# Graph network of four residual layers: a pipeline of stages over one set of tiles, and four lanes with own tiles and banks

**Profiler page.** One profiled execution on the slowest core, in us unless ns is written; L12 is line 12 of the kernel. 1 busy time (PEld: TensorE's weight loads), 2 busy tenths in 40 slices (PEclk: granted clock), 3 DMA queues, 4 the chain that ended last, 5 costly groups with the idle time before them and its releaser, 6 DMA issues.

```text
span 701.3 us, 15429 instructions
## 1 busy us (share of the span) xinstructions
PE 671.1 (96%) x4948; PEld 645.0 (92%) x4948; DVE 609.2 (87%) x1840; ACT 491.8 (70%) x1062; POOL 345.9 (49%) x648
## 2 busy tenths in 40 slices
PE   6788999999999999999999999999999999999975
PEld 5677999999999999999999999999999999999965
DVE  6668999999999999999999999999999999987542
ACT  4456787777777877777778787777777877776541
POOL 2325545655455456554554565545545655445220
PEclk9999999999999999999999999999999999999996
DMA  8010111110011111100111111101111100000000
GB/s 262 31 31 30 33 46 46 46 45 34 11 45 45 45 45 45 45 32 13 45 45 45 45 45 45 38 7 45 45 45 45 45 15 15 15 7 10 16 20 26
DMA packets 29030, 27.94 MB, mean 40 GB/s; under 512 B 2256, under 2 KB 28752, under 8 KB 29008
## 3 DMA queue, kind: packets, MB, share of 16 engines
q1 hardware_dynamic: 29008, 27.67, 12.2%
HBM read 19.27 MB, written 8.39 MB: 39 GB/s over the span
## 4 chain that ended last, share of the span: by engine, by line
PE 89%; DVE 1%; POOL 1%; ACT 1%; issue 0%; ACTq 0%; POOLq 0%
PE ps_l L286 36%; PE ps_l1b L297 15%; PE ps_u L286 13%; PE ps_l1b L286 12%; PE ps_ex L297 7%; PE ps_l L267 2%; PE ps_adj L267 2%; PE ps_s L310 1%; PE ps_adj L275 1%; ACT x L472 0%; POOL rstd L966 0%; POOL rstd L977 0%; DVE sup_lo L653 0%; POOL res L959 0%; DVE stats L659 0%
## 5 line engine op out<-in xcount | busy, mean ns | idle before, releaser
L959 POOL TENSOR_TENSOR res<-agg,x 128x512 f32<-128x512 f32 x32 | 51.8, 1619 | 203.7 <-ACT agg L604 203.7
L472 ACT ACTIVATE x<-res,shift,rstd 128x256 f32<-128x256 f32 x256 | 136.2, 591 | 14.8 <-POOL shift L968 11.7
L659 DVE BATCH_NORM_STATS2 stats<-res 128x6 f32<-128x256 f32 x256 | 95.7, 416 | 2.5 <-POOL res L959 1.1
L297 PE MATMUL ps_ex<-eT_full,x_in 128*128 128x256 f32 x256 | 60.5, 379 | 0.1
L297 PE MATMUL ps_l1b<-w_raw,h1T_full 128*128 128x256 f32 x256 | 60.6, 379 | 0.0
L297 PE MATMUL ps_l1b<-w_raw,h2T_full 128*128 128x256 f32 x256 | 60.5, 379 | 0.0
L952 POOL TENSOR_TENSOR x_b<-x,b_rows 128x512 f32<-128x512 f32 x32 | 45.1, 1411 | 21.7 <-ACT x L472 21.7
L803 DVE SCALAR_TENSOR_TENSOR link_terms<-adj_in,eye 128x256 f32<-128x256 f32 x64 | 55.2, 901 | 0.0
L653 DVE TENSOR_TENSOR sup_lo<-ps_l1b,sup_hi 128x512 fp32r<-128x512 f32 x64 | 44.1, 689 | 10.3 <-ACT sup_hi L467 10.3
L467 ACT ACTIVATE a1T_hi<-ps_l 128x512 fp32r<-128x512 f32 x32 | 19.1, 598 | 47.1 <-PE ps_l L286 47.1
L297 PEld LDWEIGHTS ps_ex<-eT_full,x_in 128*128 128x128 f32 x256 | 46.2, 190 | 5.2 <-issue 0.2
(11 more groups left out here) (149 smaller groups left out, 2735.1 us busy)
## 6 DMA issues: line engine op xcount, KB each, us to landing
x_in<-in_x_dram SPq DMA_DIRECT2D x32, 256.0 KB, 2.7
adj_in<-in_adj_dram SPq DMA_DIRECT2D x32, 256.0 KB, 3.0
out_dram<-x SPq DMA_DIRECT2D x32, 256.0 KB, 3.0
w_raw<-in_L_gnn_W_dram SPq DMA_DIRECT2D x3, 256.0 KB, 6.1
wc_raw<-in_L_gnn_W_dram SPq DMA_DIRECT2D x1, 512.0 KB, 5.6
w_raw<-in_L_gnn_w_dram SPq DMA_DIRECT2D x1, 256.0 KB, 2.9
wg_raw<-in_L_gnn_W_dram SPq DMA_DIRECT2D x1, 256.0 KB, 6.6
b_rows<-in_L_gnn_b_dram SPq DMA_DIRECT2D x2, 128.0 KB, 5.2
```

The source lines that it names most:

```text
L297: mm = pe.matmul(dst[:, rt, :], left[:, ct, rt * P:(rt + 1) * P], right[:, ct, :], start=(ct == 0), stop=(ct == NT - 1), skip_group_check= ...
L472: ins = act.activation(dst[:, rt, :], res[n][:, rt, :], ACT.Identity, bias=shift[n][:, rt:rt + 1], scale=rstd[n][:, rt:rt + 1])
L659: ins = dve.bn_stats(stats[n][:, rt, :], res[n][:, rt, :])
L959: pool.tensor_tensor(res[2][:], agg[:], x2[slot % 2][:], ALU.add).then_inc(res_ok[2], 1)
```

**Timings so far.**

- median of 3 runs: 704.06 us (703.23 to 706.83)
- profiled execution: 703.12 us, span 701.3 us
- TensorE (PE) busy: 671.1 us, 96%
- VectorE (DVE) busy: 609.2 us, 87%
- ScalarE (ACT) busy: 491.8 us, 70%
- GpSimd (POOL) busy: 345.9 us, 49%
- chain that ended last: PE 89%, DVE 1%, POOL 1%, ACT 1%
- DMA queue of loads and stores: 12.2% of 16 engines' span

**Computes.**

```python
def L0(x, A_shape, w, a):
    y = x @ w
    s = y @ a
    A = s[..., :, None] + s[..., None, :]
    A = jnp.tanh(A / 8.0) * 8.0
    A = jnp.where(A >= 0, A, 0.1 * A)
    A = jnp.exp(A) * A_shape
    A = A / jnp.sum(A, axis=-1, keepdims=True)
    A = A * jnp.sum(A_shape, axis=-1, keepdims=True)
    return A @ x @ w
def L1(x, adj, W1, b1, W2, b2, W3, b3):      # layer(x, W, b) = adj @ (x @ W) + b
    x = relu(layer(x, W1, b1))
    x = relu(layer(x, W2, b2))
    return layer(x, W3, b3)
def L2(x, adj, W, b):                        # norm = dinv * max(adj != 0, eye) * dinv
    return jnp.tanh(norm @ (x @ W) + b)
def L3(x, adj, W):
    deg = jnp.sum(adj, axis=-1, keepdims=True)
    agg = adj @ x / jnp.maximum(deg, 1e-6)
    return relu(jnp.concatenate([x, agg], axis=2) @ W.T)

x = layernorm(x + L0(x, adj, w, a))
x = layernorm(x + L1(x, adj, W1, b1, W2, b2, W3, b3))
x = layernorm(x + L2(x, adj, W, b))
x = layernorm(x + L3(x, adj, W))
```

**Patch.** The lanes take the place of the steps. Lane k works on graphs k, k+4, k+8 and so on, and has own tiles and two own PSUM banks, even and odd, which its products use in turn; tiles are reused within the lane (half for all split operands, xn for x1 to x3, agg, hT). Every operation has a stage number on its engine, a group of four graphs is 160 slots long, and the operation of lane k is issued at slot START[k] + stage, with starts 0, 20, 40, 60. The numbers are read modulo 160, so a graph reaches into the next group. Most waits that guarded a shared tile against the graph before are gone; a few against the lane's graph before stay. The statistics and the aggregation of a normalization now stand next to each other on VectorE. The keep_warm calls inside the loop and at the end are gone, the one ahead of the loop stays.

The diff, cut; for ScalarE, VectorE and GpSimd a part of the calls with their stage numbers stands for all:

```diff
-RING = 4
+LANES = 4
+SLOTS = 160
+START = (0, 20, 40, 60)
...
+        half = [split(f"half{k}") for k in range(LANES)]
+        z = [split(f"z{k}") for k in range(LANES)]
+        hT = lanes("hT", [NT, N])
+        res = lanes("res", [NT, F])
+        xn = lanes("xn", [NT, F])
+        x1_b3 = lanes("x1_b3", [NT, F])
+        agg = lanes("agg", [NT, F])
+        x4 = lanes("x4", [NT, F])
...
+        even = [ctx.enter_context(nc.psum_tensor(f"even{k}", [P, NT, F], F32)) for k in range(LANES)]
+        odd = [ctx.enter_context(nc.psum_tensor(f"odd{k}", [P, NT, F], F32)) for k in range(LANES)]
...
         def steps(eng, step):
 
-            for k in range(RING):
-                step(k, 0, k)
-            with eng.Fori(1, QUADS) as q:
-                for k in range(RING):
-                    step(q * RING + k, q, k)
-            for k in range(RING):
-                step(G + k, QUADS, k)
-
-        def live(g):
-
-            return not isinstance(g, int) or 0 <= g < G
+
+            for q in (0, 1):
+                for s in range(SLOTS):
+                    step(q, s)
+            with eng.Fori(2, QUADS) as q:
+                for s in range(SLOTS):
+                    step(q, s)
+            for s in range(SLOTS):
+                step(QUADS, s)
+
+        def due(q, s, stage):
+
+
+            for k in range(LANES):
+                lag, at = divmod(START[k] + stage, SLOTS)
+                quad = q - lag
+                if at == s and (not isinstance(quad, int) or 0 <= quad < QUADS):
+                    yield k, quad, quad * LANES + k
...
+            def step(q, s):
+                for k, quad, g in due(q, s, 36):
+                    if not first_quad(quad):
+                        pe.wait_ge(res_ok[3], g + 1 - LANES)
+                    elif k == LANES - 1:
+                        pe.wait_ge(w_lo["wc"], 2)
+                    pe.wait_ge(s_ok, g + 1)
+                    spread(odd[k][:, 0, :], s_col[k], s_mm)
+                for k, quad, g in due(q, s, 46):
+                    if not first_quad(quad):
+                        pe.wait_ge(v_ok, g + 1 - LANES)
+                    elif k == LANES - 1:
+                        pe.wait_ge(w_lo["wc"], 2)
+                    pe.wait_ge(adj_loaded[k], 16 * quad + 16)
+                    turn(even[k], adj_in[k], adjT_mm)
+                for k, quad, g in due(q, s, 46):
+                    if first(g):
+                        turn_wc()
+                for k, quad, g in due(q, s, 55):
+                    pe.wait_ge(x_loaded[k], 16 * quad + 16)
+                    pe.wait_ge(e_full, g + 1)
+                    product_f32(odd[k], x_in[k], eT[k], ExT_mm)
+                for k, quad, g in due(q, s, 64):
+                    if first(g):
+                        pe.wait_ge(w_lo["w0"], 1)
+                    pe.wait_ge(ExT_lo, g + 1)
+                    product(even[k], half[k], W0, l0_mm)
+                for k, quad, g in due(q, s, 82):
+                    pe.wait_ge(x1_lo, g + 1)
+                    pe.wait_ge(adj_lo, g + 1)
+                    product(odd[k], half[k], adjT[k], a1T_mm)
+                for k, quad, g in due(q, s, 85):
+                    if first(g):
+                        pe.wait_ge(w_lo["w1"], 1)
+                    pe.wait_ge(a1T_lo, g + 1)
+                    product(even[k], W1, half[k], h1_mm)
+                for k, quad, g in due(q, s, 93):
+                    if first(g):
+                        pe.wait_ge(w_in["w2"], 16)
+                    pe.wait_ge(h1_full, g + 1)
+                    product_f32(odd[k], hT[k], raws["w2"], sup2_mm)
+                for k, quad, g in due(q, s, 97):
+                    pe.wait_ge(sup2_lo, g + 1)
+                    product(even[k], half[k], adjT[k], h2_mm)
+                for k, quad, g in due(q, s, 103):
+                    if first(g):
+                        pe.wait_ge(w_in["w3"], 16)
                     pe.wait_ge(h2_full, g + 1)
+                    product_f32(odd[k], hT[k], raws["w3"], sup3_mm)
+                for k, quad, g in due(q, s, 109):
                     pe.wait_ge(sup3_lo, g + 1)
+                    product(even[k], adjT[k], half[k], o3_mm)
+                for k, quad, g in due(q, s, 123):
                     pe.wait_ge(msg_lo, g + 1)
                     pe.wait_ge(link_ok, g + 1)
+                    product(odd[k], half[k], (linkT[k],), a2T_mm)
+                for k, quad, g in due(q, s, 133):
+                    if first(g):
+                        pe.wait_ge(w_lo["wg"], 1)
+                    pe.wait_ge(a2T_lo, g + 1)
+                    product(even[k], half[k], WG, agg_mm)
+                for k, quad, g in due(q, s, 159):
+                    pe.wait_ge(x3_ok, g + 1)
+                    turn(odd[k], xn[k], x3T_mm)
+                for k, quad, g in due(q, s, 171):
+                    if first(g):
+                        pe.wait_ge(w_lo["wc"], 2)
+                    pe.wait_ge(x3T_lo, g + 1)
+                    product(even[k], half[k], WN, z_mm)
+                for k, quad, g in due(q, s, 173):
+                    pe.wait_ge(x3T_lo, g + 1)
+                    product(odd[k], half[k], WS, u_mm)
+                for k, quad, g in due(q, s, 181):
                     pe.wait_ge(z_lo, g + 1)
+                    product(even[k], adjT[k], z[k], v_mm)
...
         @block.scalar
...
+                for k, quad, g in due(q, s, 64):
+                    act.wait_ge(x1_ok, g + 1)
+                    copy(half[k][0][:], xn[k][:], x1_hi)
...
+                for k, quad, g in due(q, s, 73):
+                    act.wait_ge(a1T_mm, g + 1)
+                    copy(half[k][0][:], odd[k][:], a1T_hi)
...
+                for k, quad, g in due(q, s, 106):
                     act.wait_ge(shift_ok[1], g + 1)
+                    apply_norm(k, xn[k], x2_ok)
...
         @block.vector
...
+            def norm_mean_var(n, k, g):
                 dve.wait_ge(res_ok[n], g + 1)
                 for rt in range(NT):
+                    ins = dve.bn_stats(stats[k][:, rt, :], res[k][:, rt, :])
                 ins.then_inc(stats_ok[n], 1)
+                dve.wait_ge(stats_ok[n], g + 1)
+                dve.memset(wait_pad[k][:], 0.0)
                 for rt in range(NT):
+                    ins = dve.bn_aggr(mean_var[k][:, rt, :], stats[k][:, rt, :])
                 ins.then_inc(mean_var_ok[n], 1)
...
+                for k, quad, g in due(q, s, 86):
+                    dve.wait_ge(a1T_hi, g + 1)
+                    rest(half[k][1][:], odd[k][:], half[k][0][:], a1T_lo)
...
+                for k, quad, g in due(q, s, 117):
                     dve.wait_ge(o3_mm, g + 1)
                     dve.wait_ge(x1_b3_ok, g + 1)
+                    dve.tensor_tensor(res[k][:], even[k][:], x1_b3[k][:], ALU.add).then_inc(res_ok[1], 1)
+
+                for k, quad, g in due(q, s, 118):
+                    norm_mean_var(1, k, g)
...
         @block.gpsimd
...
+            def norm_rstd(n, k, g):
+
+                pool.wait_ge(mean_var_ok[n], g + 1)
+                pool.tensor_tensor(var_eps[k][:], mean_var[k][:, :, 1], eps2[:], ALU.add).then_inc(var_ok[n], 1)
+                pool.tensor_tensor(neg_mean[k][:], zero2[:], mean_var[k][:, :, 0], ALU.subtract)
+                pool.wait_ge(var_ok[n], g + 1)
+                pool.tensor_tensor(rstd[k][:], var_eps[k][:], minus_half2[:], ALU.pow).then_inc(rstd_ok[n], 1)
+                pool.wait_ge(rstd_ok[n], g + 1)
+                pool.tensor_tensor(shift[k][:], neg_mean[k][:], rstd[k][:], ALU.mult).then_inc(shift_ok[n], 1)
...
+                for k, quad, g in due(q, s, 128):
+                    norm_rstd(1, k, g)
...
```

More of the change, by code:

```diff
@@ L50, in split, with lanes @@
             return sb(name + "_hi", [NT, width], F32R), sb(name + "_lo", [NT, width], F32R)
+        def lanes(name, shape, dt=F32):
+            return [sb(f"{name}{k}", shape, dt) for k in range(LANES)]
         def sem(name):
@@ L84, in resnorm_gnn_stack @@
[L84 to L104, removed]
@@ L125, in resnorm_gnn_stack @@
[L125 to L130, removed]
+        x_in = lanes("x_in", [NT, F])
+        adj_in = lanes("adj_in", [NT, N])
+        adjT = [split(f"adjT{k}", N) for k in range(LANES)]
+        linkT = lanes("linkT", [NT, N], F32R)
+        adjT_full = lanes("adjT_full", [NT, N])
+        gate = lanes("gate", [NT, N])
@@ new lines, in resnorm_gnn_stack @@
+        rowsum = lanes("rowsum", [NT])
+        inv_deg = lanes("inv_deg", [NT])
+        esum = lanes("esum", [NT])
+        inv_esum = lanes("inv_esum", [NT])
+        ratio = lanes("ratio", [NT])
+        deg_floor = lanes("deg_floor", [NT])
+        links = lanes("links", [NT])
+        dinv = lanes("dinv", [NT])
+        wait_pad = lanes("wait_pad", [1])
+        stats = lanes("stats", [NT, 6])
+        mean_var = lanes("mean_var", [NT, 2])
+        var_eps = lanes("var_eps", [NT])
+        neg_mean = lanes("neg_mean", [NT])
@@ L131, in resnorm_gnn_stack @@
```

(223 more changed lines are left out.)

638 lines of the change are left out of this document (89 added, 549 removed).

**Forecast.** The prediction took TensorE to bound the kernel, with VectorE close behind. It added 5.2 us a group over eight groups, 42 us, to 704 us, with start and end equal: 746 us, range 712 to 800 us.

**After the run.** Change in run time: +2.8%.

The changed kernel takes 724.84 us (median of 4 runs, 723.5 to 725.51) against 704.71 us. The ratio is 1.0281 with a 95% interval of 1.0249 to 1.0313: slower by 20.1 us. The profiled executions have spans of 723.6 and 701.3 us, 22.3 us apart.

What follows compares the result with a forecast made beforehand.

Steps and rivals of the forecast that it cites:

- three places a group with too short a turn (a transpose, four matmuls) or product between, 0.5 us each: TensorE waits at lane 0 h1 to sup2, lane 3 h2 to sup3 and sup3 to o3: 1.5 us a group.
- two normalizations too long for the work that stands between, 2 us a group: Some 7 us through normalization and message, against 6.1 us of products (lane 3) and 6.3 (lane 0): 2 us a group.
- VectorE's queue adds 1.7 us: VectorE's queue, nearly full and bunched, adds half as much again as the other waits: about 1.7 us a group.
- The term of a group: Sum of TensorE's predicted added waits in each group of four graphs: 5.2 us, taken for eight groups, 42 us.
- start and end I take as equal: Filling and draining the pipeline at the kernel's two ends was claimed to take as long as before, adding 0 us.
- the strongest way to the other side: Engine waits hide behind other lanes, TensorE stays full, idle ends shrink some 15 us: 689 us; chance of faster 0.14.

**Why the prediction was wrong.**

**The direction came out right by luck, and the size was wrong.** Predicted were 746 us, 42 us more than before; measured were 724.84 us, 20.1 us more. The sum had one term (waits of TensorE in each group) and set start and end as equal. That equality hid a gain of 25.6 us, and a loss of 18.6 us at the loop's jumps back had no term at all. Without that loss the changed kernel takes as long as the one before, so the slower result rests on a cost that the prediction didn't have.

**The main cause of the measured outcome is where VectorE's loop lies in its program.** At each of the five jumps back VectorE stood 2.75 to 3.05 us while code was loaded, 8 KB at a time, and TensorE stood with it. A group with such a jump took 86.97 to 88.47 us in place of 84.3 us, 18.6 us in all. With VectorE's loop written out the kernel took 706.13 us (ratio to before 1.0014, 0.9997 to 1.0031). With the loop kept and 64 tiny memsets put ahead it took 705.2 us, and with 128 of them 727.02 us. So neither the jump by itself nor the order of the lanes is to blame, but the place; and without its cost the change makes no difference that these runs can measure. In the kernel before, 18 memsets at that spot made 705.1 us into 713.75 us. The runs with memsets are single ones; their traces show the gaps and the loads at each jump, or none. The Trainium skill, "Runtime: NRT & Kernel Launch", section "Instruction fetch mechanics", says that a taken branch whose target is outside the window of loaded code makes the engine fetch it before it goes on; the trace agrees, with 3.03 us from the last instruction ahead of one jump to the first behind it. The same section of the Trainium skill gives blocks of 16 KiB, 256 instructions each; the trace has 8 KB loads on the queue that serves VectorE, by those figures 128 instructions, and 128 is the step with which the cost came back, so here the measurement decides.

**Part of the gap's cost is TensorE's clock.** The gap itself was 2.66 to 2.95 us on TensorE, the group grew by 3.7 us on average. After four of the five gaps the granted clock was at its lower level, 1.2 GHz, for 3.4 us, and groups grew by 3.8 to 4.2 us; after the one at 420 us it stayed up, at 2.4 GHz, and the group grew by 2.7 us. The window from 332 to 342 us, around one such gap, has a mean clock of 0.83. With 128 memsets ahead it was the same: 3.4 us at 1.2 GHz behind four of five gaps, and the group without it was the shortest, 87.05 us.

**Step "three places a group with too short a turn (a transpose, four matmuls) or product between, 0.5 us each": held.** TensorE waited 0.49, 0.49 and 0.46 us at just these places: ahead of lane 0's sup2, lane 3's sup3 and lane 3's o3 (in the second layer sup2 and sup3 are the features times W2 and W3, and o3 is the adjacency times sup3). The figure itself is borne out at o3 alone: the one path that the prediction had measured, 1.36 us from the end of a product to the end of its low half, took 1.41 us there to the next start. At the other two the product needs no low half but ScalarE's hT, which is there 0.92 us behind; with 1.36 us and a turn between, some 0.9 us of waiting would have come out and not 0.5, so there the number is luck.

**Step "two normalizations too long for the work that stands between, 2 us a group": failed.** TensorE had no idle time ahead of lane 3's message product (the third layer's, which needs the second normalization), nor ahead of lane 0's product behind the first normalization. With VectorE written out lane 3's residual started at 335.29 us and the message's low half ended at 341.39 us, 6.1 us later, and the product began at 341.44 us, just behind the work that stood between: the product ahead issued in 1.67 us where others of its kind take 1.50 to 1.52, so some 0.15 us were lost there at most. The estimate for this way was 7 us.

**Step "VectorE's queue adds 1.7 us": failed.** VectorE became freer: 575.2 us busy where it had 609.2 us. The link terms alone (the pass over the adjacency that counts each node's links) fell from 55.2 to 24.5 us, from 901 to 420 ns each, at the same size. Before, one pair of them, and the two groups, before and after:

```profile
277.06 0.42 DVE L803 SCALAR_TENSOR_TENSOR link_terms<-adj_in,eye 128x256 f32<-128x256 f32 x1
277.23 1.41 POOL L952 TENSOR_TENSOR x_b<-x,b_rows 128x512 f32<-128x512 f32 x1 [0.73 <-ACT x L472]
277.40 1.52 DVE L803 SCALAR_TENSOR_TENSOR link_terms<-adj_in,eye 128x256 f32<-128x256 f32 x1
...
L803 DVE SCALAR_TENSOR_TENSOR link_terms<-adj_in,eye 128x256 f32<-128x256 f32 x64 | 55.2, 901 | 0.0
```

```profile
L630 DVE SCALAR_TENSOR_TENSOR unread_links<-adj_in,eye 128x256 f32<-128x256 f32 x64 | 24.5, 420 | 0.0
```

In the kernel before 28 of the 64 began while GpSimd ran x_b (an addition of a bias), and took 1.52 us; the other 36 took 0.42 us. In the changed kernel none of the 64 ran beside a GpSimd instruction. The 28 times 1.10 us are the whole difference. That VectorE was called bunched and nearly full was read from the kernel before, and didn't carry over. With VectorE written out TensorE had no waits for it in a group but the one of 0.46 us at o3 and the one of 0.14 us.

**The term of a group was nevertheless near: 4.2 us against 5.2 us.** The three waits are 1.4 us of it. At two of them a turn stands ahead, and from its start to the next product it takes 1.09 us where it took 0.44, and ahead of the third the eight matmuls of a message product take 1.70 us to the next start, where they took 0.95 us; so the three spots cost some 2.1 us (0.65 + 0.65 + 0.75), waits included. The other 2.1 us lie in small lengthenings of 0.02 to 0.2 us at many products (a product of twelve matmuls issues in 1.44 us, not 1.42; an f32 product with a spread behind it in 1.73 us, not 1.54). Their cause wasn't tried. So that the term came near is in part luck: 3.7 of its 5.2 us rest on the two steps that failed. Times seven groups the term is 29.3 us; the prediction took it eight times, though between the first and the last of eight groups lie seven.

**Step "start and end I take as equal": failed, by 25.6 us.** The last graph starts close behind the first of its group. From the first to the last graph's message product of the last group it takes 34.6 us, where the even pipeline took 54.9 us, a gain of 20.3 us; another 5.3 us are saved ahead of the first and behind the last, in these two traces (the first message product began at 54.4 us in the changed kernel, and at 51.7 to 56.2 us in the runs that wrote its VectorE loop out or put memsets ahead). The prediction had named this, with 15 us, as the strongest way to the other side, and left it out of the sum. It nearly pays for the fuller price of the groups: 29.3 - 25.6 = 3.7 us of span remain, and the profiled run with VectorE written out has a span 3.3 us over that of before.

**What stays open.** How near starts and own tiles share in the 4.2 us is not settled: with starts 40 slots apart and the stage numbers left as they are the kernel took 963.89 us, as TensorE waited 4.2 us for each lane's last residual before the next graph, which tells nothing of what the distance alone costs. That GpSimd's x_b is what held up the link terms is read from the two traces; no run moved one of the two. The exact place from which on the loop costs isn't known.

**What to carry to other kernels.**

Look at the first instruction of each engine's loop body for idle time put down to "issue" in every pass, and at the packets of the instruction queues; if both are there, the place of the loop in that engine's program is likely to cost time, and moving it by a few instructions, or writing that engine's loop out, is a test of a few lines. Before two versions are compared, take this cost out of both, as it can be larger than what the change does (20 us here, against a change that then made no measurable difference). A pipeline's distance between graphs is paid once at the end: sum the last group apart from the steady groups.

**What the hardware showed that was not expected.**

- The place of a loop in VectorE's program decided about 3% of the time: 724.84 us as it was, 705.2 us with 64 instructions more ahead, 727.02 us with 128 more, and 713.75 in place of 705.1 us for the kernel before with 18 more. Each jump then cost 2.3 to 3.05 us of VectorE.
- A pass of a badly placed loop loads five pieces of 8 KB, four of them 1.8 to 2.7 us apart from about the jump on (in the kernel before with 18 more, the first two of the four 4.1 us apart); a well placed loop loads nothing at all for 460 us and more. Straight code loads a piece every 39 to 45 us and shows no wait.
- A gap of 2.7 to 3 us on TensorE was followed by 3.4 us at 1.2 GHz four times in five, and again four times in five with 128 instructions more ahead.
- Passes of VectorE over 128x256 f32 with two operands (the link terms) took 1.52 us where they began while a GpSimd addition of 1.41 us ran, and 0.42 us elsewhere, 28 times against 36.
